# Sums three halves behind, and one chunk in each plain job through ScalarE and GpSimd

## The edit

`SUM_LAG` goes from 2 to 3. In each plain job, the second chunk of the first half is not multiplied by VectorE: ScalarE copies T from PSUM into `prod0`, and GpSimd multiplies it there, in place. The waits of the other engines count the two kinds of chunk apart.

```diff
-SUM_LAG = 2
+SUM_LAG = 3
...
+def by_gpsimd(m, h, c):
+    n, b = HALVES[m]
+    return JOBS[n][0] != "quad" and (b, c) == (0, 1)
+def gpsimd_before(i):
+    return sum(by_gpsimd(*chunk) for chunk in CHUNKS[:i])
+def dve_before(i):
+    return i - gpsimd_before(i)
...
         # ScalarE
-            for group in range(GROUPS_OF_SUMS):
-                store(group)
+            for m in range(len(HALVES) + SUM_LAG):
+                if m < len(HALVES):
+                    for i, (h, c) in enumerate(chunks_of(JOBS[HALVES[m][0]]), chunks_before(m)):
+                        if by_gpsimd(m, h, c):
+                            act.wait_ge(t_ready, i + 1)
+                            nc.scalar.activation(prod0[:, m % H0BUF, c], tps[:, i % TBUF], ACT.Copy).then_inc(taken, 1)
+                if m >= SUM_LAG and ((m - SUM_LAG) % PLACES == PLACES - 1 or m - SUM_LAG == len(HALVES) - 1):
+                    store((m - SUM_LAG) // PLACES)
...
         # GpSimd, for each half in order, ahead of the quad's add
+                    if by_gpsimd(m, h, c):
...
+                        pool.wait_ge(taken, gpsimd_before(i + 1))
+                        nc.gpsimd.tensor_tensor(prod0[:, m % H0BUF, c], prod0[:, m % H0BUF, c], multiplier(job, h, b, c),
+                                                ALU.mult).then_inc(multiplied, 1)
...
         # TensorE, half(m)
-                        pe.wait_ge(prod_ready, i - TBUF + 1)
+                        if by_gpsimd(*CHUNKS[i - TBUF]):
+                            pe.wait_ge(taken, gpsimd_before(i - TBUF + 1))
+                        else:
+                            pe.wait_ge(prod_ready, dve_before(i - TBUF + 1))
...
         # TensorE, sum_half(m) of a plain job
-                    pe.wait_ge(prod_ready, chunks_before(m) + 2)
+                    end = chunks_before(m) + 2
+                    pe.wait_ge(prod_ready, dve_before(end))
+                    if gpsimd_before(end) > gpsimd_before(end - 2):
+                        pe.wait_ge(multiplied, gpsimd_before(end))
...
         # VectorE
+                    if by_gpsimd(m, h, c):
+                        continue
```

More of the change, by code:

```diff
@@ L64, in quads_before @@
     return sum(JOBS[n][0] == "quad" for n, _ in HALVES[:m])
+def by_gpsimd(m, h, c):
+    n, b = HALVES[m]
+    return JOBS[n][0] != "quad" and (b, c) == (0, 1)
+CHUNKS = [(m, h, c) for m, (n, _) in enumerate(HALVES) for h, c in chunks_of(JOBS[n])]
+def gpsimd_before(i):
+    return sum(by_gpsimd(*chunk) for chunk in CHUNKS[:i])
+def dve_before(i):
+    return i - gpsimd_before(i)
 def x_slot(k):
@@ L124, in build @@
         prod_ready = sem("prod_ready")
+        taken = sem("t_taken")
+        multiplied = sem("multiplied_by_gpsimd")
         added = sem("added")
@@ L130, in build, with multiplier @@
         block = ctx.enter_context(nc.Block())
+        def multiplier(job, h, b, c):
+            at = b * HB + c * CH
+            part = slice(at, at + CH)
+            if job[0] == "pair":
+                return xs[:, x_slot(2 * job[1] + 1), part].unsqueeze(1).to_broadcast([128, 2, CH])
+            slot = MULTIPLIERS[multiplier_of(job)][2]
+            if job[0] == "quad":
+                return mult[:, slot, h, part].unsqueeze(1).to_broadcast([128, 2, CH])
+            return mult[:, slot, :, part]
         @block.sync
@@ L153, in reload_multiplier @@
                 before = max(p for p in range(i) if MULTIPLIERS[p][2] == MULTIPLIERS[i][2])
-                sp.wait_ge(prod_ready, chunks_before(last_half_of(before) + 1))
+                end = chunks_before(last_half_of(before) + 1)
+                sp.wait_ge(prod_ready, dve_before(end))
+                if gpsimd_before(end):
+                    sp.wait_ge(multiplied, gpsimd_before(end))
                 for b in range(2):
@@ L183, in _ @@
                 if k >= XT - 4 and x_slot(k + 2) == k:
-                    sp.wait_ge(prod_ready, chunks_before(2 * JOBS.index(("pair", 7)) + 2))
+                    end = chunks_before(2 * JOBS.index(("pair", 7)) + 2)
+                    sp.wait_ge(prod_ready, dve_before(end))
+                    if gpsimd_before(end):
+                        sp.wait_ge(multiplied, gpsimd_before(end))
                     sp.wait_ge(t_ready, chunks_before(2 * JOBS.index(("diag", 0)) + 2))
@@ L229, in _ @@
             pool.wait_ge(ones_ready, 5)
+            seen = set()
             for m, (n, b) in enumerate(HALVES):
-                if JOBS[n][0] == "quad":
-                    pool.wait_ge(prod_ready, chunks_before(m) + 4)
+                job = JOBS[n]
+                for i, (h, c) in enumerate(chunks_of(job), chunks_before(m)):
+                    if by_gpsimd(m, h, c):
+                        if job[:2] + (b,) not in seen:
+                            seen.add(job[:2] + (b,))
+                            if job[0] == "pair":
+                                pool.wait_ge(x_loaded[2 * job[1] + 1][b], 16)
+                            else:
+                                k = multiplier_of(job)
+                                pool.wait_ge(mult_loaded[MULTIPLIERS[k][2]][b], 16 * nth_in_slot(k, b))
+                        pool.wait_ge(taken, gpsimd_before(i + 1))
+                        nc.gpsimd.tensor_tensor(prod0[:, m % H0BUF, c], prod0[:, m % H0BUF, c], multiplier(job, h, b, c),
+                                                ALU.mult).then_inc(multiplied, 1)
+                if job[0] == "quad":
+                    end = chunks_before(m) + 4
+                    pool.wait_ge(prod_ready, dve_before(end))
                     into = prod0[:, m % H0BUF].rearrange("p c a n -> p (c a n)")
@@ L326, in _ @@
         def _(dve):
[L327 to L335, removed]
             seen = {JOBS[0][:2] + (0,)}
```

## The program it belongs to

```python
row, col = np.triu_indices(32, k=1)
p, q = x[:, row], x[:, col]                      # x: 2048 x 32 x 64, f32
out = jnp.einsum('bni,oni,bno->bn', p, kernel, q)  # out: 2048 x 496
```

## The kernel as it stood

| what | us | share of the span |
|---|---|---|
| profiled execution, its own time | 607.04 | |
| span in the profile | 605.3 | 100% |
| TensorE matmul busy | 575.4 | 95% |
| VectorE busy | 563.4 | 93% |
| GpSimd busy | 510.4 | 84% |
| ScalarE busy | 12.1 | 2% |
| chain that ended last: GpSimd `prod` L237 | | 83% |
| chain that ended last: VectorE `prod` L352 | | 9% |

### Its profile

One profiled execution on the slowest core, in us unless ns is written; L12 is line 12 of the kernel. 1 busy time (PEld: TensorE's weight loads), 2 busy tenths in 40 slices (PEclk: granted clock), 3 DMA queues, 4 the chain that ended last, 5 costly groups with the idle time before them and its releaser, 6 DMA issues.

```text
span 605.3 us, 21350 instructions
## 1 busy us (share of the span) xinstructions
PE 575.4 (95%) x10144; PEld 176.9 (29%) x10144; DVE 563.4 (93%) x496; ACT 12.1 (2%) x19; POOL 510.4 (84%) x123
## 2 busy tenths in 40 slices
PE   7998999899899989998999899899989998999896
PEld 3222322233232323222322233232323222332221
DVE  4988999899899989998999899899989998999895
ACT  0000000000000000000000000000000000000000
POOL 2857899599689978997799879689977998799865
PEclk9999999999999999999999999999999999999999
DMA  8998610000500010004400001530100402340010
GB/s 291 403 408 303 247 54 15 19 11 19 188 19 11 21 44 18 19 19 156 182 19 15 20 11 54 184 128 11 54 15 11 159 19 68 131 146 2 1 38 36
DMA packets 23510, 54.06 MB, mean 89 GB/s; under 512 B 2304, under 2 KB 11008, under 8 KB 23424
## 3 DMA queue, kind: packets, MB, share of 16 engines
q1 hardware_dynamic: 20832, 47.98, 22.4%
q10 hardware_dynamic: 2592, 4.72, 2.1%
HBM read 47.97 MB, written 4.72 MB: 87 GB/s over the span
## 4 chain that ended last, share of the span: by engine, by line
POOL 83%; DVE 9%; PE 4%; DMA 1%; POOLq 1%; SPq 1%; issue 0%; ACT 0%; ACTq 0%; DVEq 0%
POOL prod L237 83%; DVE prod L352 9%; PE rps L305 2%; PE tps L251 2%; DMA mult<-x_multipliers 1%; POOLq L97 1%; SPq L164 0%; ACT sums L210 0%; SPq L163 0%; SPq L144 0%; SPq L140 0%; ACTq L212 0%; DVEq L350 0%
## 5 line engine op out<-in xcount | busy, mean ns | idle before, releaser
L237 POOL TENSOR_TENSOR prod<-prod 128x2048 f32<-128x2048 f32 x112 | 509.5, 4595 | 87.0 <-DVE prod L352 87.0
L352 DVE TENSOR_TENSOR prod<-tps,mult 128x1024 f32<-128x1024 f32 x464 | 526.5, 1215 | 32.8 <-PE tps L251 30.1
L251 PE MATMUL tps<-xs,weights 64*32 64x512 f32 x7680 | 462.4, 592 | 2.7 <-DMA xs<-x_t 1.3
L251 PEld LDWEIGHTS tps<-xs,weights 64*32 64x32 f32 x7680 | 128.6, 106 | 309.4 <-DVE prod L352 210.5
L305 PE MATMUL rps<-prod,ones_quad 64*32 64x512 f32 x1792 | 120.3, 592 | 21.2 <-POOL prod L237 20.5
L305 PEld LDWEIGHTS rps<-prod,ones_quad 64*32 64x32 f32 x1792 | 32.3, 106 | 90.4 <-issue 47.8
L352 DVE TENSOR_TENSOR prod<-tps,xs 128x1024 f32<-128x1024 f32 x32 | 37.6, 1217 | 2.0 <-PE tps L251 1.8
L305 PE MATMUL rps<-prod,ones_pair 64*32 64x512 f32 x384 | 25.4, 589 | 0.0
L210 ACT ACTIVATE sums<-rps 128x512 f32<-128x512 f32 x18 | 10.8, 599 | 590.0 <-PE rps L305 586.2
L259 PE MATMUL tps<-xs,weights 64*32 64x512 f32 x256 | 15.4, 589 | 0.0
L305 PEld LDWEIGHTS rps<-prod,ones_pair 64*32 64x32 f32 x384 | 7.6, 107 | 13.0 <-issue 13.0
(11 more groups left out here) (1 smaller groups left out, 0.1 us busy)
## 6 DMA issues: line engine op xcount, KB each, us to landing
mult<-x_multipliers SPq DMA_DIRECT2D x21, 1024.0 KB, 8.2
xs<-x_t SPq DMA_DIRECT2D x31, 512.0 KB, 13.8
weights<-w_t SPq DMA_DIRECT2D x56, 128.0 KB, 2.1
sums_t<-sums ACTq DMA_DIRECT2D x18, 256.0 KB, 2.1
mult<-x_multipliers SPq DMA_DIRECT2D x4, 256.0 KB, 4.7
weights<-w_t SPq DMA_DIRECT2D x12, 64.0 KB, 1.8
xs<-x_t SPq DMA_DIRECT2D x2, 256.0 KB, 4.2
```

Of the source, the lines that this page charges most:

```text
L237: nc.gpsimd.tensor_tensor(into, into, other, ALU.add).then_inc(added, 1)
L251: last = nc.tensor.matmul(tps[32 * q:32 * q + 32, buf, row, :], weights[E * row:E * row + E, slot, at:at + 32], x_part(row, k, b, c), star ...
L352: nc.vector.tensor_tensor(into, tps[:, i % TBUF], multiplier(job, h, b, c), ALU.mult).then_inc(prod_ready, 1)
```

## Expected

The prediction took GpSimd's adds to pace the quad stretches and TensorE to bind the gaps after the change: 607.6 - 24 + 1 = 584.6 us, then 583.5 with a little more lead of TensorE, between 577 and 590.

## On the chip

Run time went down by 3.3%.

| kernel | median us | ratio to before | 95% interval |
|---|---|---|---|
| before (4 runs beside it) | 607.59 | 1 | |
| with the change (4 runs, 587.18 to 589.48) | 587.88 | 0.9674 | 0.9657 to 0.9691 |

The account below looks back on a forecast made before the run.

Parts of the forecast that it names:

- The main cause: Gaps of 6.81 us before GpSimd's runs of adds: TensorE's sum stands until the add ends, costing VectorE 2.10 us.
- TensorE binds next: In a plain job with later sums, TensorE's chunks and sums bind; the quad starts at about 108.95 instead of 111.14.
- six blocks of 0.87 us: TensorE in a plain job: two chunks, a sum, two chunks, a sum, about 0.87 us each, from 102.58 to 107.8.
- the moved chunk's 1.14 us: VectorE in a plain job: the chunk given to GpSimd takes 1.14 us away, but most becomes waiting for TensorE.
- 11 x 2.2 = 24 us: Saving over the eleven gaps before GpSimd's runs of adds: 2.2 us per gap, 24 us off in all.
- about 1 us back: At the kernel's end, the last sum waits for GpSimd's product behind the last add: about 1 us lost.
- The last step: For the whole kernel, a little more lead of TensorE takes the forecast from 584.6 to 583.5 us.
- the sum's 584.6: Total for the whole kernel before the extra lead of TensorE: 607.6 - 24 + 1 = 584.6 us.
- The rival: GpSimd's product takes some 7 us and delays the adds that pace everything; kernel ends near 612 us; slower given 0.03.
- the estimated 2.3: GpSimd's product of half an add's elements takes an estimated 2.3 us and fits in what is left of the gap.

## Review

### Why the prediction was right, and where its sum was off

**The main cause was named rightly.** The prediction was that the time lay in the gaps between GpSimd's runs of adds, where TensorE's sum waited for the last add ahead of the next quad's chunks. It put the changed kernel at 583.5 us, between 577 and 590; 587.88 was measured. Before, that sum waited 1.71 us in the plain job that was looked at, and VectorE idled 2.10 us for it; in the changed kernel TensorE's blocks follow one another there without a wait. With the sums three halves behind and nothing else changed, the kernel took 586.78 us against 607.29: the whole gain of the change (587.88 against 607.59) and no less. With only the chunk moved through ScalarE and GpSimd it took 610.76 us. So the cause of the outcome is the later sum, not the split of the products.

**That TensorE binds next was right.** The prediction counted six blocks of 0.87 us on TensorE in a plain job (two chunks, a sum, two chunks, a sum) and had the next quad start 4.85 us after the plain job's first product. Measured: 4.83. That the moved chunk's 1.14 us would become waiting was right too: VectorE waited 1.09 us for TensorE there, and with the later sums alone, so with all four chunks on VectorE, the quad started after 4.81 us, just as early. When most of the sums inside the plain jobs were cut out, that start fell to 3.76 us with the moved chunk and only to 4.53 without it.

A page of the profile that puts TensorE at 95% busy before and 98% after does not by itself say that: the same matmuls were at 95% while they waited on GpSimd's adds. The Trainium skill (Perfetto Trace Analysis, Identifying the Most-Contended Engine) warns that matmul busy time is not a good measure of how close TensorE is to roofline, its peak. This case agrees that the busy time misleads: the 496 chunks and 136 sums, at the 0.86 us at which blocks follow one another in the timeline (99.68 to 100.54), make an estimated 544 us, 90% of the span before and 93% after, where the page shows 575.4 and 572.7 us busy. Nor does the chain's 74% on TensorE say it: in the quad stretches twelve adds still follow one another in 54.6 us, so GpSimd still has no slack there. The timeline of one plain job, in which TensorE's blocks follow without a wait, and the kernel with fewer sums are what show it.

**The step that was off is the multiplication "11 x 2.2 = 24 us".** It multiplied what one plain job saves by all eleven of them; they gave 21.0 us. Seven gave 15.5 us, 2.2 each as computed; the other four gave 5.5 instead of 8.8. The largest part is that the gap also covered a reload: in two places a diag job follows the last use of a group's multipliers (the values that T is multiplied with), and the next ones are fetched within that job. Before, that fetch fitted into the 7 us until the next quad; now the quad could start after about 4.8 us, and VectorE waited 1.43 and 1.75 us for the load. With these two reloads left out, the part with the eleven plain jobs was 2.75 us shorter. Some 0.4 us each was lost in two jobs where ScalarE copies out a group of sums at the same moment; that was read from the trace, not tried.

**The end was slightly under-sized.** The prediction gave "about 1 us back" for the end, where the last sum waits for GpSimd's product behind the last add. It measured 1.47 us: the last sums waited 1.31 us for GpSimd's product of 2.40 us. With the later sum alone the end took 25.3 us, as before. In the medians the moved chunk thus costs about a microsecond (587.88 against 586.78 us), which is not clear of noise, since the intervals of the ratios overlap; in the traces it costs 1.5 at the end.

**The rest.** The last step, from the sum's 584.6 to 583.5 us "with a little more lead of TensorE", had no row behind it, and it moved the forecast away from the result: TensorE started the plain job 1.49 us ahead of VectorE (97.96 to 99.45), against 1.52 before (102.58 to 104.10). The three misses, 3.0 us in the multiplication, 0.5 at the end and 1.1 here, lie on one side; less 0.45 us gained at the start, they make up nearly all of the 4.4 us between 583.5 and 587.88. The rival, a product on GpSimd of some 7 us, did not come: it took 2.40 us against the estimated 2.3.

### What to carry to other kernels

When a change bundles a reordering with a transfer of work, ask of each gap who ends it last, and then who would end it next: here the freed microsecond of VectorE stood behind TensorE's queue and bought nothing. Running the two parts singly showed it: the reordering alone took 586.78 us, both together 587.88. When one gap's saving is multiplied by their number, look first at what else each gap was hiding, such as reloads, copies out, the end of the kernel. Work given to a slower engine can also lengthen the end, where nothing overlaps it any more: here GpSimd's product of 2.40 us, in place of 1.14 on VectorE, added 1.47.

### What the runs showed of the hardware

TensorE's granted clock fell after waits of about one to two and a half microseconds, and it did so in some executions and not in others. Where the last two sums waited 1.31 us for GpSimd's product, one sum after a wait of 1.0 to 1.7 us, they took 1.95 us at a granted clock of 1.00 in the profiled execution of the changed kernel, but 3.40 us at 0.59 with the chunk moved alone and 3.51 us at 0.66 with two reloads left out. Those figures mean that much of these stretches ran at the lower of the two levels, 1.2 GHz instead of 2.4. Of the seven executions with the chunk moved alone, two took 608.8 and 608.9 us, both with a mean granted clock of 0.999, and five took 610.5 to 611.1 us, with 0.993 to 0.997. What decides between the two was not tried. In the kernel before, a sum waited 1.71 us ahead of the quad and the clock stayed up: that sum took 1.09 us.

With fewer sums in the plain jobs, a wait of 2.52 us at a reload was followed by a chunk of 1.96 us instead of 1.09. So a kernel that gives TensorE more idle time can lose part of its gain to the clock: there the cut took 4.5 us off the part with the eleven plain jobs, and 1.7 us came back at the end.
